# Attention over eight images: TensorE's wait for turned quarters, GpSimd's wait for the weighing, and the place of the first additions

**Profile.** One profiled execution on the slowest core, in us unless ns is written; L12 is line 12 of the kernel. 1 busy time (PEld: TensorE's weight loads), 2 busy tenths in 40 slices (PEclk: granted clock), 3 DMA queues, 4 the chain that ended last, 5 costly groups with the idle time before them and its releaser, 6 DMA issues. The chain is left out here.

```text
span 1712.1 us, 31295 instructions
## 1 busy us (share of the span) xinstructions
PE 1627.6 (95%) x8212; PEld 809.0 (47%) x8212; DVE 1128.2 (66%) x2249; ACT 961.6 (56%) x1434; POOL 614.9 (36%) x656
## 2 busy tenths in 40 slices
PE   5879999999999999999999999999999999999998
PEld 4434444444444444444444444444444444444454
DVE  6776666666666666666666666666666666666764
ACT  2646556556556556556556556556556556556553
POOL 3442344332344332344332344332344332322120
PEclk8989999999999999999999999999999999999999
DMA  9335544555544555545545555545544555544544
GB/s 297 69 68 96 101 86 86 97 111 119 102 86 86 122 110 95 101 86 110 122 86 96 109 101 110 98 86 119 102 86 86 97 112 95 101 74 90 106 86 87
DMA packets 615813, 174.49 MB, mean 102 GB/s; under 512 B 592112, under 2 KB 614768, under 8 KB 615792
## 3 DMA queue, kind: packets, MB, share of 16 engines
q1 hardware_dynamic: 615792, 174.24, 51.2%
HBM read 16.91 MB, written 8.39 MB: 15 GB/s over the span
## 5 line engine op out<-in xcount | busy, mean ns | idle before, releaser
L347 PE MATMUL ps<-x_turn,q_t 128*128 (+1 forms) x2688 | 654.8, 382 | 67.1 <-DMA x_turn<-t_nat 43.5
L396 PE MATMUL ps<-probs_t,x_nat 128*128 128x512 f16 x3072 | 715.1, 379 | 1.1 <-DMA probs_t<-wqk 1.0
L774 DVE TENSOR_TENSOR wqk<-score,wqk 128x1024 f16<-128x1024 f32 x256 | 329.8, 1288 | 312.7 <-ACT score L629 312.5
L627 ACT ACTIVATE wqk<-score,exp_bias,exp_scale 128x1024 f16<-128x1024 f32 x256 | 316.8, 1237 | 367.5 <-DVE exp_bias L834 367.5
L396 PEld LDWEIGHTS ps<-probs_t,x_nat 128*128 (+1 forms) x3072 | 300.6, 98 | 351.4 <-issue 3.3
L347 PEld LDWEIGHTS ps<-x_turn,q_t 128*128 128x128 f16 x2688 | 258.0, 98 | 395.1 <-issue 70.7
L620 ACT ACTIVATE wqk<-ps 128x512 f32<-128x512 f32 x384 | 226.2, 589 | 333.8 <-PE ps L347 333.6
L984 POOL TENSOR_TENSOR q_s<-q_s 128x256 f32<-128x256 f32 x64 | 51.5, 804 | 840.4 <-ACT q_s L607 840.3
L629 ACT ACTIVATE score<-score,exp_bias,exp_scale 128x1024 f32<-128x1024 f32 x256 | 314.6, 1229 | 0.0
L806 DVE CUSTOM_DVE_ANT_0 score<-wqk,ps 128x512 f32<-128x512 f32 x256 | 175.3, 685 | 110.7 <-ACT wqk L620 68.2
L806 DVE CUSTOM_DVE_ANT_0 score<-wqk,ps,row_max 128x512 f32<-128x512 f32 x256 | 191.0, 746 | 70.5 <-PE ps L347 44.1
(11 more groups left out here) (87 smaller groups left out, 666.9 us busy)
## 6 DMA issues: line engine op xcount, KB each, us to landing
x_res<-in_x_dram SPq DMA_DIRECT2D x8, 1024.0 KB, 7.0
out_dram<-x_res SPq DMA_DIRECT2D x7, 1024.0 KB, 4.9
probs_t<-wqk SPq DMA_TRANSPOSE x256, 4.3
wqk<-in_L_conv_W_qkv_dram SPq DMA_DIRECT2D x4, 512.0 KB, 6.7
x_turn<-in_x_dram SPq DMA_DIRECT2D x2, 1024.0 KB, 12.5
wv<-in_L_conv_W_qkv_dram SPq DMA_DIRECT2D x2, 512.0 KB, 11.1
wo<-in_L_conv_W_out_dram SPq DMA_DIRECT2D x1, 1024.0 KB, 11.3
x_nat<-in_x_dram SPq DMA_DIRECT2D x1, 1024.0 KB, 13.1
```

The costliest lines, as they stand in the source:

```text
L347: mm = pe.matmul(ps[:, bank, :], q_t[:, half, l, left, u * P:(u + 1) * P], x_blocks(k, g, r, n, c), start=(begin and (l, r) == (0, 0)), st ...
L396: mm = pe.matmul(ps[:, Y_BANK + c, :], lhs, probs_t[:, half_of, r, j, :], start=(j == 0 and (l, r) == (0, 0)), stop=(j == JT - 1 and (l, r ...
L627: act.activation(probs_n[:, row, 0, :], score[:, row, :], ACT.Exp, bias=exp_bias[:, row:row + 1], scale=exp_scale[:, half:half + 1]).then_ ...
L774: dve.tensor_tensor(probs_n[:, row, 1, :], score[:, row, :], probs_n[:, row, 0, :], ALU.subtract).then_inc(probs_split, 1)
```

**Starting point.**

| | before |
|---|---|
| time, median of 3 runs | 1716.05 us (1714.06 to 1717.59) |
| the profiled execution's time | 1713.87 us |
| its span | 1712.1 us |
| mean granted TensorE clock | 0.991 of full speed |
| TensorE matmul busy | 1627.6 us (95%) |
| VectorE busy | 1128.2 us (66%) |
| ScalarE busy | 961.6 us (56%) |
| GpSimd busy | 614.9 us (36%) |

**Reference program.**

```python
xf = x.reshape(B, -1, C)
qkv = jnp.einsum('bnc,cd->bnd', xf, W_qkv)
qkv = qkv.reshape(B, -1, h, 3 * C)
q, k, v = jnp.split(qkv, 3, axis=-1)
atten = jnp.einsum('bihd,bjhd->bijh', q, k) * scale
atten = jax.nn.softmax(atten, axis=2)
res = jnp.einsum('bijh,bjhd->bihd', atten, v)
res = res.reshape(B, -1, h * C)
res = jnp.einsum('bnd,dc->bnc', res, W_out) + b_out
res = res + xf
```

**Change tried.** TensorE's wait on `x_landed` at the start of a pair asked for every quarter that had been turned up to the pair before. It now asks for the number that was reached when the image began. The wait before `q_bank` in a pair's second half asks for one quarter less than the pair's number and is left out for the last image. GpSimd's wait on `y_made`, ahead of its writes into `x_nat`, asks for the count of the image's first pair instead of that of the pair at hand. VectorE's first group of additions, `add_out(..., 0)`, moves from before joins 22 and 21 to behind them and their exponent bias.

```diff
@@ TensorE, unit
-                landed = 32 * (PAIRS - HEADS) if last_image else 32 * k
                 if u == 0:
                     pe.wait_ge(q_split, f + 1)
                     if not half and later:
-                        pe.wait_ge(x_landed, landed)
+                        pe.wait_ge(x_landed, 32 * HEADS * (k // HEADS))
...
-                    if half and later:
-                        pe.wait_ge(x_landed, landed)
+                    if half and later and not last_image:
+                        pe.wait_ge(x_landed, 32 * (k - 1))
                     q_bank(k + half, 1 - half, 0)
                     q_bank(k + half, 1 - half, 1)
@@ VectorE, unit
                 if u == 1 and not (last and half):
                     q_part(f + 1, 1 - half)
-                if u == 1 and later:
-                    add_out(k - 1, f - 2, half, 0)
                 join_22(n)
                 join_21(n)
...
                 if u == 1 and later:
+                    add_out(k - 1, f - 2, half, 0)
                     add_out(k - 1, f - 2, half, 1)
@@ GpSimd, prepare
                 if later:
-                    pool.wait_ge(y_made, 4 * k)
+                    pool.wait_ge(y_made, 4 * HEADS * (k // HEADS))
```

**Effect.** Run time went down by 2.7%.

The changed kernel takes 1669.28 us (median of 4 runs, 1668.26 to 1670.53) against 1716.27 us before (4 runs); the ratio is 0.9728, 95% interval 0.9711 to 0.9745. It is faster by 47 us, or 2.7%. The profiled execution has a span of 1667.8 us, 44.3 us less than before. The granted TensorE clock is 0.990 of full speed (0.991 before), so the clock is no part of the difference.

A forecast was written before the change was run, and what follows sets the result against it. The prediction took TensorE to set the end, its one recurring wait being for the next image's turned quarter. From 1716 us it took 33 for the waits and 7 for the additions: 1676 us, between 1668 and 1687.

The forecast's parts named there:

- 33 us from TensorE's waits: TensorE at pair starts: 20 of 27 waits for the turned quarter go, 35 us by starts, 32 by profile; 33 taken.
- 7 us from the additions: Join 22 before product "3": moving the first additions saves TensorE 0.11 us, twice a pair, 7 us over 31 pairs.
- 1.75 us a pair: TensorE at a pair's start: the next pair could start at 1075.12 but starts at 1076.87, so 1.75 us is lost.
- The wait doesn't hide another: TensorE at a pair's start: no other wait seems hidden, since nine matmuls between one pair's halves run without a gap.
- GpSimd's wait: GpSimd's wait goes from three pairs in four; claimed to give nothing, as the turn is issued long after its work.
- The rival, VectorE needing the gap to catch up: Additions hold join 12 and TensorE, the gap returning as another wait: 1770 us at worst, 1734 with a third; slower 0.02.

**Why the prediction was right, and which term was off.**

The prediction said 1676 us, between 1668 and 1687, made of two terms: 33 us from TensorE's waits and 7 us from the additions. Measured were 1669.3 us, a gain of 47 us. Its direction and mechanism held; the two terms were mis-sized in opposite directions. That these errors in part cancelled was luck, and the time lies only 1.3 us above the lower end of the range.

**The main cause.** TensorE stood idle at the starts of 27 pairs, waiting for a quarter of the next image to be turned; 20 of these pairs don't read that quarter. With TensorE's two relaxed waits alone the kernel went from 1714.9 to 1685.1 us, 29.8 us or about two thirds of the gain, and the waits for the quarter from 27 to 7. The quarter came late because SyncE issued its turns behind a transpose that itself waits for VectorE: with all waits as before but the turns issued ahead of that transpose, the kernel took 1674.3 us and none of the 27 waits was left.

**The gap was counted in full, 1.75 us a pair.** It was worth 1.48 us. In the kernel with the relaxed waits alone, the nine matmuls across a pair's start took 2.37 us instead of 2.10, and the next group began 0.27 us late; before, the wait had covered that. 20 pairs x 1.48 us are 29.6 us, where I had said 33; measured were 29.8 us, within 27.3 to 32.9 us.

**"The wait doesn't hide another" was therefore only nearly right.** It was argued from the boundary between the halves of one pair, where nine matmuls run through. That boundary lies within the body of the program's loop over pairs, and the pair's start is where the loop turns; the small stall showed only there. The kernel before had such starts without a wait, in its last image: the nine matmuls across them took 2.18 and 2.16 us. They show that a pair's start is not quite free, though with 0.05 to 0.08 us and not with 0.27.

**Moving the first additions behind joins 22 and 21 was put at 7 us.** Behind the relaxed waits it brings 15.9 us (1685.1 to 1669.2, the latter with GpSimd's wait as before). Three things make it up. The join cost 0.20 us in one half (the step from outputs to product "3" is 1.51 us in the first two rows below, where 1.31 is undisturbed), and I had taken 0.11 us for both halves: 31 x 0.20 = 6.2 us. In the other half it cost 0.10 us. And the 0.27 us at the pair's start went too, since with the join early TensorE's weight loads no longer stand still ahead of it. The last two come to 0.37 us in the 20 pairs that lost their wait, 7.4 us. A pair within an image takes 49.27 us after the change (921.30 to 970.57) and 49.84 us with the relaxed waits alone (981.06 to 1030.90): 0.57 us, which is the sum of the three. The timelines of PE that these steps are taken from, in the kernel before and in the one with the relaxed waits alone:

```profile
1048.21 1.47 PE L373 MATMUL ps<-m_w,y_t 128*128 x12
1049.72 2.12 PE L347 MATMUL ps<-x_turn,q_t 128*128 x9
```

```profile
981.06 2.12 PE L347 MATMUL ps<-x_turn,q_t 128*128 x9
...
1030.90 2.12 PE L347 MATMUL ps<-x_turn,q_t 128*128 x9
```

Of the 15.9 us, 13.6 us are explained so. In the profiled executions 2.0 us more of the difference lie ahead of everything that was changed: the matmuls behind TensorE's longest wait start at 98.39 us with the relaxed waits alone and at 96.40 us with the additions moved too, and between 28 and 34 us the mean granted clock was 0.62 of full speed in the first and 1.00 in the second. Whether the executions that were not profiled had the same is not shown.

**The two terms depend on each other.** The additions moved alone brought 4.4 us (1710.5 us). The 0.1 us saved ahead of a pair's start went into a longer wait for the quarter, 46.9 us in sum instead of 43.5, since the quarter lands when it lands. What is left are the 0.20 us of the other half, 6.2 us by this account, inside the interval of 3.4 to 6.7 us for the 4.4 measured. 29.8 and 4.4 make 34.2 us; together the changes bring 45.7 us against the same runs of before. The two parts were summed in the prediction as if they were independent, and it came near the total because one was put too high and the other too low.

**GpSimd's wait was put at nothing, and that was right.** With that wait put back into the changed kernel the time was 1669.2 us, the same. In the kernel before, GpSimd had split the quarter at 1009.21 us, 11 us before the first turn was issued at 1020.62.

**The rival, VectorE needing the gap to catch up, did not come.** With the first additions behind the joins, all four stand ahead of join 12, which is still in time, as at the end of this half:

```profile
995.45 0.21 DVE L835 TENSOR_SCALAR exp_bias<-row_max,neg_scale 128x1 f32<-128x1 f32 x1
995.77 1.66 DVE L794 SCALAR_TENSOR_TENSOR x_res<-ps,row_fac,x_res 128x256 f32 x4
997.34 0.73 DVE L807 CUSTOM_DVE_ANT_0 score<-wqk,ps,row_max 128x512 f32<-128x512 f32 x1
```

This is the timeline of VectorE in the kernel after. The additions run as one block of 1.66 us and join 12 ends at 998.1; the next product that needs it comes behind product "6", which starts at 999.74 in the same trace. No wait of PE for row maxima was added: 14.2 us in 5 times, most of it in one wait of 10.6 us.

What TensorE's instruction queue does in the 0.27 us is not shown; the profile calls this time "issue". What is shown is that it is there with the join late, behind the first additions (2.37 us for nine matmuls with the relaxed waits alone, 2.36 us with the turns issued early) and not with the join early, ahead of them (2.10 us), and that it goes with the turn of the loop: with the turns issued early and the join late, the nine matmuls took 2.13 us where the program leaves the loop. In the short loop over the last image's pairs a turn cost only 0.05 to 0.08 us; why it cost less there stays open.

**What to carry to other kernels.**

A semaphore wait should ask for the youngest thing that the next instruction reads, not for the newest that has been made; where the two differ by a stage of prefetching, a late prefetch stalls work that doesn't need it. Before relaxing the wait, look for what sits behind it: take the loss at a boundary from starts of instructions, look for the same boundary at a place without the wait, and expect small stalls (here 0.27 us) that the large one had covered. Small waits just ahead of a large one gain nothing until the large one is gone, so measure such parts together and one by one.

**What the runs showed of the hardware.**

In the rows below GpSimd and VectorE slow each other, and the one that starts second pays. The timeline of both, first in the kernel before, then in the kernel after:

```profile
1001.56 1.16 POOL L1042 TENSOR_TENSOR t_nat<-stage,t_nat 128x512 f16<-128x512 f32 x1
...
1002.10 1.70 DVE L774 TENSOR_TENSOR wqk<-score,wqk 128x1024 f16<-128x1024 f32 x1 [0.81 <-ACT score L629]
```

```profile
973.80 1.22 DVE L775 TENSOR_TENSOR wqk<-score,wqk 128x1024 f16<-128x1024 f32 x1
973.99 2.03 POOL L1042 TENSOR_TENSOR t_nat<-stage,t_nat 128x512 f16<-128x512 f32 x1
...
976.77 2.05 POOL L1054 TENSOR_TENSOR x_nat<-stage,x_nat 128x512 f32 x1 [0.19 <-POOL x_nat L1051]
...
978.02 0.82 DVE L782 TENSOR_SCALAR row_fac<-row_inv,res_scale 128x4 f32<-128x4 f32 x1
```

Before, GpSimd's subtraction was under way when VectorE's began, and VectorE's took 1.70 us instead of 1.23. After, VectorE was 0.19 us ahead and kept its 1.22 us, while GpSimd's took 2.03 us instead of 1.16. The second one ended 1.08 us after the first had ended in the kernel before, and 1.00 us in the kernel after: nearly its own undisturbed length, so it got little done while the first was running. The third row is a subtraction that now also runs beside VectorE's (2.05 us, where it was 1.16 us), and it keeps a VectorE instruction of 4 elements until its own end, 0.82 us instead of 0.23. The groups of the kernel after show the sum, 423 ns in the mean where the kernel before had 229 ns:

```profile
L782 DVE TENSOR_SCALAR row_fac<-row_inv,res_scale 128x4 f32<-128x4 f32 x64 | 27.1, 423 | 8.1
```

With GpSimd's wait put back, both the x_nat subtraction (1158 ns) and this row (229 ns) are as before, while GpSimd's t_nat subtraction stays at 2006 ns. It is the moved additions, which shift VectorE, that turned that one around: with them alone it took 2002 ns, with TensorE's two waits alone 1157 ns. What GpSimd's wait moved did not reach the end, as the equal times show; the slower t_nat subtraction came with the additions, and its part was not measured by itself. The Trainium skill, in GPSIMD Engine Reference, section 1, Specifications, says that GpSimd's SBUF interfaces are shared with VectorE and contended by VectorE instructions with two SBUF inputs or in a two-port mode; the trace agrees, with 1.16 against 2.03 us for one subtraction of GpSimd and 1.23 against 1.70 us for one of VectorE.

TensorE has little left inside a pair. Six 512-wide matmuls and the start of the next group lie 1.29 us apart (950.47 to 951.76), 0.215 us each. By the Trainium skill, TensorE: Matmul & The Clock Gate, section "Wait — 56ns, not 53.3ns?", back-to-back matmuls of 512 columns start 215.7 ns apart at the 2.4 GHz level; the trace agrees, at a granted clock of 0.990. What is left of the waits for turned quarters is the 11.4 us at the starts of seven images. With all waits as before but the turns issued early these seven were gone as well; that change and this one were not run together.
